# Both MLPs of a four-layer kernel: fp32 products against three passes over split operands

## The diff under test

Each operand of both products is split into `hi`, its copy in fp32r, and `lo`, what is left (`full - hi`), and each product is three passes: hi x hi, hi x lo, lo x hi. ScalarE makes `hi` of weights and transposed inputs, GpSimd `lo` of the weights, VectorE `lo` of the inputs and both parts of the hidden blocks, which pass through a ring of three. TensorE transposes the next batch after the first pair of Y instead of ahead of it. VectorE splits all hidden blocks of a batch before it normalises the next. GpSimd adds the bias to the residual. The second MLP loads its own weights in its stage, behind its first input.

```diff
+        h = sb("h", [P, RING, G * P])
+        hT_hi, hT_lo = (sb(n, [P, M, G * P], F32R) for n in ("hT_hi", "hT_lo"))
...
             load(0, None)
+            if raw:
+                sp.dma_start(w["w1"].rearrange("p k n -> p (k n)"), raw[0]).then_inc(w1_loaded, 16)
+                sp.dma_start(w["w2"].rearrange("p k n -> p (k n)"), raw[1]).then_inc(w2_loaded, 16)
...
         def _(pe):
+            def thrice(o, stationary, moving, start, stop):
+                (s_hi, s_lo), (m_hi, m_lo) = stationary, moving
+                pe.matmul(o, s_hi, m_hi, start=start, stop=False)
+                pe.matmul(o, s_hi, m_lo, start=False, stop=False)
+                return pe.matmul(o, s_lo, m_hi, start=False, stop=stop)
...
             def main(i, new):
-                pe.wait_ge(xnT_ready, per_batch(i, KT, KT))
                 for m in range(M):
                     pe.wait_ge(h_done, per_batch(i, M, m + 1))
                     for kt in range(KT):
-                        last = pe.matmul(H[m % 4][:], w["w1"][:, kt, m * P:(m + 1) * P], xnT[:, kt, :], start=(kt == 0), stop=(kt == KT - 1))
+                        if m == 0:
+                            pe.wait_ge(x_lo_ready, per_batch(i, KT, kt + 1))
+                            pe.wait_ge(w_lo_ready, kt + 1)
+                        cols = slice(m * P, (m + 1) * P)
+                        last = thrice(H[m % 4][:], (w1_hi[:, kt, cols], w1_lo[:, kt, cols]), (xnT_hi[:, kt, :], xnT_lo[:, kt, :]), kt == 0, kt == KT - 1)
                     last.then_inc(h_ready, 1)
-                if new is not None:
-                    prepare(new)
+                pe.wait_ge(w_lo_ready, len(pieces))
                 for pair in range(G // 2):
+                    if pair == 1 and new is not None:
+                        prepare(new)
                     pe.wait_ge(y_done, per_batch(i, 2, pair + 1))
...
                             if g == 0:
-                                pe.wait_ge(h_done, per_batch(i, M, m + 5))
-                            last = pe.matmul(Y[pair][:, k, :], hT[:, m, g * P:(g + 1) * P], w["w2"][:, m, :], start=(m == 0), stop=(m == M - 1))
+                                pe.wait_ge(h_lo_ready, per_batch(i, M, m + 1 + RING))
+                            last = thrice(Y[pair][:, n, :], (hT_hi[:, m, tokens], hT_lo[:, m, tokens]), (w2_hi[:, m, :], w2_lo[:, m, :]), m == 0, m == M - 1)
...
         def _(dve):
...
+            def split_hidden(i, m):
+                dve.wait_ge(h_done, per_batch(i, M, m + 5))
+                dve.tensor_copy(hT_hi[:, m, :], h[:, m % RING, :]).then_inc(h_hi_ready, 1)
+                dve.wait_ge(h_hi_ready, per_batch(i, M, m + 1))
+                dve.tensor_tensor(hT_lo[:, m, :], h[:, m % RING, :], hT_hi[:, m, :].bitcast(F32), ALU.subtract).then_inc(h_lo_ready, 1)
+
             def main(i, new):
+                for m in range(M):
+                    split_hidden(i, m)
                 if new is not None:
                     prepare(new)
...
         def _(pool):
...
+                for n, (full, hi, lo) in enumerate(pieces):
+                    if n == 1 and not raw:
+                        inverse(i)
+                    pool.wait_ge(w_hi_ready, n + 1)
+                    pool.tensor_tensor(lo, full, hi.bitcast(F32), ALU.subtract).then_inc(w_lo_ready, 1)
...
         def _(act):
...
                     act.wait_ge(h_ready, per_batch(i, M, m + 1))
+                    act.wait_ge(h_lo_ready, per_batch(i, M, m + 1))
-                    act.activation(hT[:, m, :], H[m % 4][:], gelu, bias=w["b1"][:, m:m + 1]).then_inc(h_done, 1)
+                    act.activation(h[:, m % RING, :], H[m % 4][:], gelu, bias=w["b1"][:, m:m + 1]).then_inc(h_done, 1)
+                if new is not None:
+                    take_turned(new)
...
-        with nc.Block() as block:
-            @block.sync
-            def _(sp):
-                start_l3m(sp)
-                wait_l3m(sp)
-        gelu_mlp(nc, NB, mlp_weights("l3m"), consts, hidden[5], hidden[5], out, ACT.Gelu, False, "l3m_", None)
+        gelu_mlp(nc, NB, mlp_weights("l3m"), consts, hidden[5], hidden[5], out, ACT.Gelu, False, "l3m_", (dram["l3m_w1"], dram["l3m_w2"]))
```

More of the change, by code:

```diff
@@ L1536, in _, with gelu_mlp @@
             rotate(act, NB, step)
-def gelu_mlp(nc, NB, w, consts, src, resid_in, dst, gelu, rms, tag, prefetch):
+def gelu_mlp(nc, NB, w, consts, src, resid_in, dst, gelu, rms, tag, raw):
     G = 4
@@ L1548, in gelu_mlp @@
     NI = NB // G
+    RING = 3
     with ExitStack() as st:
@@ L1557, in sem @@
             return sems.new(tag + name)
-        x, xn, out, resb = sb("x", [P, G, E]), sb("xn", [P, G, E]), sb("out", [P, G, E]), sb("resb", [P, 2, G, E])
+        x, xn, out, resb = sb("x", [P, G, E]), sb("xn", [P, G, E]), sb("out", [P, G, E]), sb("resb", [P, G, E])
         res = sb("res", [P, G, E])
         stats, mv, ve, rstd, sqm = sb("stats", [P, G, 6]), sb("mv", [P, G, 2]), sb("ve", [P, G]), sb("rstd", [P, G]), sb("sqm", [P, G])
-        xnT, hT = sb("xnT", [P, KT, G * P]), sb("hT", [P, M, G * P])
+        w1_hi, w1_lo = (sb(n, [P, KT, F], F32R) for n in ("w1_hi", "w1_lo"))
+        w2_hi, w2_lo = (sb(n, [P, M, E], F32R) for n in ("w2_hi", "w2_lo"))
+        xfull = sb("xfull", [P, KT, G * P])
+        xnT_hi, xnT_lo = (sb(n, [P, KT, G * P], F32R) for n in ("xnT_hi", "xnT_lo"))
+        h = sb("h", [P, RING, G * P])
+        hT_hi, hT_lo = (sb(n, [P, M, G * P], F32R) for n in ("hT_hi", "hT_lo"))
         XT = [st.enter_context(nc.psum_tensor(f"{tag}XT{i}", [P, 512], F32)) for i in range(KT)]
@@ L1567, in gelu_mlp @@
         x_loaded, res_loaded, stored = sem("x_loaded"), sem("res_loaded"), sem("stored")
+        w1_loaded, w2_loaded = sem("w1_loaded"), sem("w2_loaded")
+        w_hi_ready, w_lo_ready = sem("w_hi_ready"), sem("w_lo_ready")
         chain_sem, ve_ready, rstd_ready, xn_ready, resb_ready = sem("chain"), sem("ve_ready"), sem("rstd_ready"), sem("xn_ready"), sem("resb_ready")
-        xt_ready, xnT_ready = sem("xt_ready"), sem("xnT_ready")
-        h_ready, h_done = sem("h_ready"), sem("h_done")
+        xt_ready, xfull_ready, x_hi_ready, x_lo_ready = sem("xt_ready"), sem("xfull_ready"), sem("x_hi_ready"), sem("x_lo_ready")
+        h_ready, h_done, h_hi_ready, h_lo_ready = sem("h_ready"), sem("h_done"), sem("h_hi_ready"), sem("h_lo_ready")
         y_ready, y_done = sem("y_ready"), sem("y_done")
         block = st.enter_context(nc.Block())
+        pieces = [(w["w1"][:, kt, :], w1_hi[:, kt, :], w1_lo[:, kt, :]) for kt in range(KT)]
+        for half in range(2):
+            ms = slice(half * M // 2, (half + 1) * M // 2)
+            pieces.append((w["w2"][:, ms, :], w2_hi[:, ms, :], w2_lo[:, ms, :]))
         def rows(ap, i):
@@ L1595, in load, with load_residual @@
                     sp.wait_ge(xn_ready, per_batch(before, 1, 1))
+                sp.dma_start(x[:], rows(src, i)).then_inc(x_loaded, 16)
+            def load_residual(i, before):
+                if before is not None:
                     sp.wait_ge(resb_ready, per_batch(before, 1, 1))
-                sp.dma_start(x[:], rows(src, i)).then_inc(x_loaded, 16)
                 sp.dma_start(res[:], rows(resid_in, i)).then_inc(res_loaded, 16)
@@ L1604, in _ @@
             load(0, None)
+            if raw:
+                sp.dma_start(w["w1"].rearrange("p k n -> p (k n)"), raw[0]).then_inc(w1_loaded, 16)
+                sp.dma_start(w["w2"].rearrange("p k n -> p (k n)"), raw[1]).then_inc(w2_loaded, 16)
+            load_residual(0, None)
             load(1, 0)
+            load_residual(1, 0)
             with sp.Fori(0, NI - 2) as i:
                 load(Batch(i, 2), Batch(i, 1))
-                store(i)
+                store(Batch(i))
+                load_residual(Batch(i, 2), Batch(i, 1))
             store(NI - 2)
@@ L1611, in _ @@
             sp.wait_ge(stored, 16 * NI + 16)
-            if prefetch:
-                prefetch[1](sp)
         @block.tensor
         def _(pe):
+            def thrice(o, stationary, moving, start, stop):
[3 more added lines that the diff above has]
+                return pe.matmul(o, s_lo, m_hi, start=False, stop=stop)
             def prepare(i):
@@ L1628, in main @@
                     for kt in range(KT):
-                        last = pe.matmul(H[m % 4][:], w["w1"][:, kt, m * P:(m + 1) * P], xnT[:, kt, :], start=(kt == 0), stop=(kt == KT - 1))
+                        if m == 0:
[3 more added lines that the diff above has]
+                        last = thrice(H[m % 4][:], (w1_hi[:, kt, cols], w1_lo[:, kt, cols]), (xnT_hi[:, kt, :], xnT_lo[:, kt, :]), kt == 0, kt == KT - 1)
                     last.then_inc(h_ready, 1)
-                if new is not None:
-                    prepare(new)
+                pe.wait_ge(w_lo_ready, len(pieces))
                 for pair in range(G // 2):
+                    if pair == 1 and new is not None:
+                        prepare(new)
                     pe.wait_ge(y_done, per_batch(i, 2, pair + 1))
```

(74 more changed lines are left out.)

## The computation

```python
# layer 2
out = rmsnorm(attn_out, postnorm_w)
out = gelu(out @ mlp_w1 + mlp_b1) @ mlp_w2 + mlp_b2      # tanh form
return out + residual
# layer 3
h = _layer_norm(x, ln_mlp_scale, ln_mlp_offset)
h = gelu(h @ w_fc1 + b_fc1) @ w_fc2 + b_fc2              # exact form
return x + h
```

## The kernel as it stood

| what | before |
|---|---|
| time, median of 3 | 3184.81 us |
| the profiled execution's own time, and its span | 3186.26 us, 3184.5 us |
| PE, DVE, ACT, POOL busy over the span | 91%, 50%, 41%, 24% |
| granted TensorE clock, mean over the span | 0.956 |
| 1865 to 1965 us (in l2m): PE, DVE, ACT, POOL busy of 100 us | 99.45, 18.86, 21.07, 2.01 |
| 3081 to 3180 us (in l3m): PE, DVE, ACT, POOL busy of 99 us | 98.93, 18.32, 20.96, 2.01 |
| 3040 to 3065 us (entry of l3m): PE busy, granted clock | 2.77 of 25 us, 0.59 |
| weights of l3m issued; first input of l3m issued; first H product | 3046.16; 3053.79; 3065.22 us |
| VectorE addition of 128x1024 fp32 in SBUF (L1674), mean | 1.22 us |
| ScalarE GELU of 128x512 (L1710), mean | 0.689 us |
| GpSimd subtraction of 128x1024 and of 128x512 into fp32r (cross attention, L2251, L2238), mean | 2.37 and 1.29 us |
| VectorE subtraction of 128x512 into fp32r, one operand in PSUM (L2172), mean | 0.692 us |

### One profiled run, no edit

How to read it: one execution, slowest core, us unless ns; L and a number is a source line. 1 busy time by engine, 2 the same in 40 slices (tenths; PEclk the granted TensorE clock), 3 DMA queues, 4 the chain that set the end, 5 groups by cost and what they waited for, 6 DMA issues and landing times. The chain is left out here.

```text
span 3184.5 us, 51710 instructions
## 1 busy us (share of the span) xinstructions
PE 2906.1 (91%) x18392; PEld 2392.3 (75%) x18392; DVE 1604.1 (50%) x3104; ACT 1302.4 (41%) x3946; POOL 776.7 (24%) x750
## 2 busy tenths in 40 slices
PE   5777767999999999889999987999999999999969
PEld 3565555777777777678888855889998898999846
DVE  5888883544545454444555422644444544444431
ACT  1222213555555555424444412544444444444411
POOL 2333332444444444300000000322222232221100
PEclk9889788999999999989999988999999999999989
DMA  6212211000000000000000012100000000000020
GB/s 203 52 46 57 59 40 60 6 11 5 10 9 7 9 7 8 6 13 15 13 15 15 8 63 92 53 8 27 14 14 21 8 28 14 14 14 1 21 83 30
DMA packets 65210, 93.82 MB, mean 29 GB/s; under 512 B 8706, under 2 KB 50450, under 8 KB 64019
## 3 DMA queue, kind: packets, MB, share of 16 engines
q1 hardware_dynamic: 63588, 81.27, 8.6%
q0 software_dynamic: 1456, 10.49, 0.8%
HBM read 77.06 MB, written 14.68 MB: 29 GB/s over the span
## 5 line engine op out<-in xcount | busy, mean ns | idle before, releaser
L1121 POOL TENSOR_TENSOR l_prob<-l_prob,l_rinv 128x512 f32<-128x512 f32 x256 | 263.7, 1041 | 455.9 <-DVE l_rinv L1054 455.9
L1174 ACT ACTIVATE l_prob<-l_S,l_negmax 128x256 f32<-128x256 f32 x512 | 236.5, 473 | 127.2 <-DVE l_negmax L1050 121.8
L2305 ACT ACTIVATE l_k<-l_J,columns 128x512 f32<-128x512 f32 x128 | 88.2, 689 | 354.3 <-PE l_J L1906 354.0
L932 PE MATMUL l_J<-l_z,region 128*128 128x128 f32 x1024 | 212.3, 289 | 9.8 <-DMA l_u<-ctx_dram 9.8
L2172 DVE TENSOR_TENSOR l_att_lo<-l_C,l_att_hi 128x512 fp32r<-128x512 f32 x128 | 88.5, 692 | 261.5 <-ACT l_att_hi L2326 261.5
L2319 ACT ACTIVATE l_prob<-l_S,l_negmax 128x129 f32<-128x129 f32 x512 | 182.1, 368 | 88.7 <-DVE l_negmax L2157 81.1
L1520 ACT ACTIVATE l_prob<-l_S,l_negmax 128x256 f32<-128x256 f32 x256 | 119.2, 471 | 195.8 <-DVE l_negmax L1474 195.8
L933 PE MATMUL l_J<-l_u,region 128*128 128x128 f32 x1024 | 199.2, 276 | 0.0
L1060 DVE COPY l_probT<-l_T 128x512 f32<-128x512 f32 x128 | 88.6, 692 | 213.7 <-PE l_C L972 206.3
L2152 DVE TENSOR_SCALAR l_q<-l_J,l_bqs 128x512 f32<-128x512 f32 x128 | 95.7, 748 | 163.6 <-PE l_J L1906 163.6
L1050 DVE TENSOR_REDUCE l_negmax<-l_S 128x2 f32<-128x512 f32 x256 | 164.9, 686 | 25.1 <-PE l_S L947 18.7
(11 more groups left out here) (282 smaller groups left out, 7760.8 us busy)
## 6 DMA issues: line engine op xcount, KB each, us to landing
region<-v_dram SPq DMA_DIRECT2D x32, 512.0 KB, 5.0
hidden<-l_out SPq DMA_DIRECT2D x32, 128.0 KB, 1.7
region<-l_wq_dram POOLq DMA_DIRECT2D x2, 1536.0 KB, 10.9
region<-l_wi_dram POOLq DMA_DIRECT2D x2, 1536.0 KB, 14.3
l_x<-x_dram SPq DMA_DIRECT2D x8, 256.0 KB
v_dram<-l_v SPq DMA_DIRECT2D x16, 128.0 KB, 1.9
l_x_again<-x_dram SPq DMA_DIRECT2D x8, 256.0 KB
hidden<-l_out SPq DMA_DIRECT2D x8, 256.0 KB, 5.7
```

What stands on the lines that cost most here:

```text
L932: pe.matmul(o, w["wq"][s][:, f0:f0 + P], z[:, p, s * P:(s + 1) * P], start=True, stop=False)
L1121: pool.tensor_tensor(pr, pr, rinv[:, n, :].unsqueeze(2).broadcast_to([P, 2, L]), ALU.mult).then_inc(prob_ready, 1)
L1174: last = act.activation(prob[:, n % 4, it, :], S[n % 2][:, it, :], ACT.Exp, bias=negmax[:, n, it:it + 1], accum_out=rowsum[:, n, it:it + 1])
```

## A guess before measuring

TensorE was taken as the limit inside each MLP batch. The sum was 3184.8 - 41 + 7 - 6 + 1 = 3146; with small unpriced gaps between semaphores the forecast was 3148 us, range 3138 to 3164.

## Timing with the edit

Faster: a run takes 0.96% less time than it did.

The changed kernel takes 3153.77 us (median of 4 runs, 3153.41 to 3155.03) against 3184.97 us (median of 4): the ratio is 0.9904, 95% interval [0.9887, 0.9922], 31 us less. The profiled execution has a span of 3151.2 us, 33.3 us less than before.

What follows compares the result with a forecast made beforehand.

Steps and rivals of the forecast that it cites:

- The products: Inside each MLP batch: three passes instead of fp32 products take 22.4 us instead of 27.5, 41 us less in 8 batches.
- VectorE was said to keep up: Per hidden block: a copy and a subtraction, about 0.6 us each, against 1.37 us of TensorE; VectorE just keeps up.
- The rival in which splitting sets the pace: Both VectorE operations take 1.29 us, first product 20.6 us, 8 batches lose some 4 us each, near 3210 us; slower: 0.03.
- TensorE was said to wait: After half the second product, TensorE waits about 1 us for normalised rows in 6 batches: +6 to +8 us.
- The entries: Start of each MLP: second about -6 us, its weights no longer waited for; first begins 1.3 us later.
- about -6 us: Second MLP's entry: input load moves from 3053.79 to about 3046.2, the input's split adds 1.3 us.
- +1.3 in the first MLP: First MLP's entry: it begins 1.3 us later.
- The input's own split: At the entry, splitting the input adds 1.3 us.
- The weights were ready in time: Second MLP's entry: split weights, 2.4 us per 1024 columns on GpSimd, should be ready in time.

## Looking back

### Why the prediction was right in sign and size, and where it was off

The main cause of the measured 31 us is TensorE's three passes in place of fp32 products. With fp32 products back and every other part of the change kept, the kernel took 3181.86 us, the time of before (ratio 0.9994, interval [0.9985, 1.0004]); in the traces, from the first MLP's first input load to the last product, the passes are worth 32.9 us net.

- The products were said to shrink from 27.5 to 22.4 us per batch, 41 us in 8 batches. This step held: the last batch of either MLP, where nothing of a next one is in between, went from 27.71 to 22.58 us, 5.1 us. The cost was read from sets of three passes that another stage already ran at the same sizes.
- VectorE was said to keep up with two operations of 0.6 us each per hidden block. It does, but for the start of each MLP: 0.42 us for the cast and 0.69 for the subtraction, against 1.36 us of TensorE per block. The rival in which splitting sets the pace, ending near 3210 us, did not occur.
- TensorE was said to wait about 1 us in the middle of the second product in six batches, 6 to 8 us in all, since the next rows are normalised behind the last split. The trace records 5.8 us of waiting (2.7 in the second MLP, 3.1 in the first). With only the next batch's statistics moved ahead of the splits, these waits were gone, the six batches were 6.6 us shorter together and the kernel took 3144.47 us instead of 3153.77.
- The entries, the stretch from an MLP's first input load to its first product, are the step that was mis-sized. With the second MLP's weights loaded inside its stage, "about -6 us" were forecast there, and +1.3 in the first MLP, together about -5. Measured were 7.6 us less for the load and 4.8 more from input load to first product, -2.8, and +2.7 in the first MLP: together 0. The input's own split was all that had been added, 1.3 us in each MLP, and it cost only half of that: from the end of the transposes to the first product 1.54 us instead of 0.91. Missing was that GpSimd's subtractions for the weights hold up VectorE while it scales the first rows (5.52 us instead of 1.38 in the second MLP, 3.21 instead of 1.14 in the first). The weights were ready in time, as forecast; making them was what delayed the rows. With these subtractions given to VectorE, the scaling in the second MLP took 1.38 us and the entry 13.56 us instead of 16.24, though VectorE had 2.4 us more to do there.
- Not in the sum was the first batch of each MLP. It gained only 2.6 us in the second MLP and 2.8 in the first, where steady batches gained 4.1 and 4.0, so 2.7 us are missing. There GpSimd still subtracts weights and adds the residual during the first splits, and the first cast takes 2.1 us instead of 0.42, the first subtraction 2.8 instead of 0.69 (second MLP, timeline of the changed kernel, VectorE and GpSimd):

```profile
3048.89 4.73 POOL L1754 TENSOR_TENSOR l3m_w_lo<-region_l3m,l3m_w_hi 128x1024 fp32r<-128x1024 f32 x2 [5.03 <-ACT l3m_w_hi L1781]
3051.79 2.12 DVE L1718 CAST l3m_hT_hi<-l3m_h 128x512 fp32r<-128x512 f32 x1 [3.21 <-ACT l3m_h L1787]
3053.58 2.59 POOL L1745 TENSOR_TENSOR l3m_resb<-l3m_res,rows 128x1024 f32<-128x1024 f32 x1
3053.95 2.77 DVE L1720 TENSOR_TENSOR l3m_hT_lo<-l3m_h,l3m_hT_hi 128x512 fp32r<-128x512 f32 x1
```

  The late splits show in the second product: its first half and the wait behind it took 1.8 us longer than in a steady batch of the second MLP and 0.6 us longer in the first. With the weights' low parts made by VectorE, which also let GpSimd add the residual earlier, the first cast took 0.43 us and both excesses were gone, so these 2.4 us come from GpSimd's instructions beside the splits. The other 0.3 us lie in the first product and go with TensorE's granted clock. TensorE was busy for only 2.0 us of each entry of the changed kernel and ran at 0.50, the lower of its two levels (1.2 GHz); the clock rose to 1.00 (2.4 GHz) while the first product ran. In the first MLP that was 5.3 us after the product's start instead of 4.0 before the change, and the product took 2.6 us more than a steady one instead of 2.1. In the second MLP it was 2.9 us instead of 3.3, and 1.5 us more instead of 1.7.

The sum gave 3146 and the forecast 3148; the measured time lies 8 us above the sum. The entries explain about 5 us of it and the first batches nearly 3; the waits were about half a us smaller than supposed. The last us is the difference between the traces, which show 32 us of gain, and the median times, which show 31. The two larger errors come almost wholly from one cause that the sum left out: VectorE instructions that had to wait for GpSimd's.

### What to carry to other kernels

Price a change of product form from a place where the kernel already runs that form at that size, and then look at what the shorter product no longer covers: here the work of the next batch, queued behind the added splits, came into view, and moving its first half ahead of them brought more than loading the weights inside the stage did (9.3 us against 4.7 in the kernel's time, 7.4 against 5.3 in the traces from the first MLP on). Work handed to an idle GpSimd is not free for VectorE's casts, scalings and subtractions when both work on SBUF at the same time; put it where VectorE has nothing on the critical path, and mind that the next GpSimd instruction can move up into the gap, as the residual addition did in the first MLP (scaling still 3.21 us).

### What the runs showed of the hardware

Some VectorE instructions that meet a running GpSimd instruction wait for its end rather than running slower, and others are not held up at all. In a steady batch of the changed kernel (timeline, VectorE and GpSimd):

```profile
3102.05 1.34 DVE L1718 CAST l3m_hT_hi<-l3m_h 128x512 fp32r<-128x512 f32 x1 [1.42 <-ACT l3m_h L1787]
```

```profile
3100.71 2.40 POOL L1745 TENSOR_TENSOR l3m_resb<-l3m_res,rows 128x1024 f32<-128x1024 f32 x1 [9.12 <-DVE l3m_out L1731]
```

The cast starts at 3102.05, GpSimd ends at 3103.11, the cast at 3103.39, 0.28 us later, where an undisturbed one lasts 0.42. The same shows at the entry: four scalings that take 1.38 us together took 5.52 us across two GpSimd subtractions of 4.68 us, and these took no longer than elsewhere (2.34 us each). Casts, scalings and two-operand subtractions with all operands in SBUF were held up; with the weights on VectorE, two operations that read PSUM, where TensorE's products land (L1707), took 1.52 us beside a running GpSimd addition, no longer than the 1.66 us beside an idle GpSimd. The statistics, which read one operand in SBUF, were not held up either: with the statistics ahead of the splits, four of them took 1.40 us from 3092.78, as elsewhere, beside this addition:

```profile
3092.94 2.40 POOL L1751 TENSOR_TENSOR l3m_resb<-l3m_res,rows 128x1024 f32<-128x1024 f32 x1 [19.44 <-DVE l3m_out L1737]
```

The Trainium skill says the same in "SBUF — State Buffer", section "Who interferes with whom": VectorE and GpSimd share one pair of SBUF ports by an exclusive lock held for the whole instruction, and a VectorE instruction with at most one SBUF input, outside its two-port modes, does not take part. The traces agree with both halves, the cast's 1.34 us with the first, and the 1.52 and 1.40 us with the second.
